# The last sixteen tiles summed by row, with the probabilities as TensorE's weights

### Which function is being tuned?

```python
scores = (Wh @ a1)[:, None] + (We @ a2)[None, :]      # Wh = x @ W, We = ent @ W
e = jnp.where(scores > 0, scores, 0.2 * scores)
e = jnp.where(adj > 0, e, NEG_BIG)
attention = jax.nn.softmax(e, axis=1)
h_prime = attention @ ent + x
return layernorm(x + jax.nn.elu(h_prime))             # no gain, no bias, eps 1e-5
```

### Which lines change?

In the last group (tiles 16 to 31) the operands change places. Each tile's `prob` is taken as weights in four blocks of 128 rows, and the 65 columns of `ent` stream past each block, so that the sums come out with rows on the partitions. The copies to SBUF and the six transposes at the end go, and VectorE reads the sums from PSUM. The scaling of the sums of the first three groups, one VectorE multiply behind the loop before, becomes four ScalarE activations behind tile 26 in the loop; GpSimd's addition of `uniform` waits for these. For that the rescale factors, the turn of the third group, its addition and the scaling of the second group's sums come some tiles earlier. Unused buffers and semaphores are dropped (`numer_end`'s is left out below).

```diff
@@ -41,20 +41,19 @@
 BEFORE_LOOP = 4
 LEVELS_SLOT = (0, 1, 1, 1, 1, 2, 2, 4, 5, 5, 7, 7, 8, 8, 8, 9, 9, 10, 10, 10)
 COLS_AT = (-2, 3, 6, 22)
-RESCALE_AFTER = (-2, 3, 8, 31)
+RESCALE_AFTER = (-2, 3, 8, 24)
 COPY_AFTER = (5, 9, 18)
-TURN_AT = (7, 16, 23)
-TAKE_AT = (10, 18, 27)
+TURN_AT = (7, 16, 20)
+TAKE_AT = (10, 18, 23)
 ENT_AT = -2
 ENT_SUM_AT = 4
 BARE_AT = 26
 UNIFORM_AFTER = 31
-SCALE_AFTER = (19, 23, 11)
+SCALE_AFTER = (19, 19, 26)
 X_LESS_AT = 26
 APART = 5
-TURN_END_AT = (2, 2)
-EXP_FIRST = True
 WARM = 4
+ROWS_FROM = sum(GROUPS[:-1])
 FILL = 2
 FILL_SMALL = 24
 SMALL = 64
@@ -261,16 +259,18 @@
         moments_made = sem("moments_made")
         log_var_made = sem("log_var_made")
         last_sums = sem("last_sums")
-        last_copied = sem("last_copied")
-        last_turned = sem("last_turned")
         last_made = sem("last_made")
         rstd_made = sem("rstd_made")
         centered_made = sem("centered_made")
         centered_by_pool = sem("centered_by_pool")
         y_out_made = sem("y_out_made")
         y_out_by_pool = sem("y_out_by_pool")
-        last_scaled = sem("last_scaled")
-        end_copied = sem("end_copied")
+
+        def columns(c):
+            return slice(c * FE, (c + 1) * FE)
+
+        def end_sums_of(n):
+            return numer[(G - 1 + n) % 2][:, 0:CH * FE].rearrange("p (c f) -> p c f", f=FE)
 
         def tile_of(buf, t, n=1):
             return buf[:, t * N_I:(t + n) * N_I]
@@ -319,7 +319,7 @@
                     nc.gpsimd.tensor_tensor(uniform[:, :, :], bare[:, :].unsqueeze(2).to_broadcast([P, CH, FE]),
                                             ent_sum[:, :].unsqueeze(1).to_broadcast([P, CH, FE]),
                                             ALU.mult).then_inc(uniform_made, 1)
-            pool.wait_ge(last_scaled, 1)
+            pool.wait_ge(scaled_made, (G - 2) * CH)
             pool.wait_ge(uniform_made, 1)
             nc.gpsimd.tensor_tensor(scaled[:, :, :], scaled[:, :, :], uniform[:, :, :], ALU.add).then_inc(uniform_added, 1)
             pool.wait_ge(moments_made, CH // 2)
@@ -503,23 +503,14 @@
             for t in range(TILES - APART, TILES):
                 make_end_z(1, t)
 
-            dve.wait_ge(acc_made, G - 1)
-            dve.wait_ge(rescale_made, G - 1)
-            nc.vector.tensor_tensor(scaled[:, :, :], acc[:, :, :], rescale[:, G - 1, :].unsqueeze(2).to_broadcast([P, CH, FE]),
-                                    ALU.mult).then_inc(last_scaled, 1)
-            dve.wait_ge(sums_turned, G - 1)
-            for n in range(2):
-                dve.wait_ge(last_sums, 1)
-                nc.vector.tensor_copy(numer_sb[:, HALVES[n]], numer[(G - 1) % 2][0:FE, HALVES[n]]).then_inc(last_copied, 1)
-
             def halves_of(n):
                 return slice(n * CH // 2, (n + 1) * CH // 2)
 
             def finish_sums(n):
                 part = halves_of(n)
-                dve.wait_ge(last_turned, n + 1)
+                dve.wait_ge(last_sums, 1)
                 dve.wait_ge(uniform_added, 1)
-                nc.vector.tensor_tensor(acc[:, part, :], (turned, absent)[n][:, 0:CH * FE].rearrange("p (c f) -> p c f", f=FE)[:, part, :],
+                nc.vector.tensor_tensor(acc[:, part, :], end_sums_of(0)[:, part, :],
                                         scaled[:, part, :], ALU.add).then_inc(last_made, 1)
 
             def divide(n):
@@ -554,9 +545,9 @@
             divide(0)
             finish_sums(1)
             find_moments(0)
-            dve.wait_ge(last_turned, 3)
+            dve.wait_ge(last_sums, 2)
             dve.wait_ge(last_made, 2)
-            nc.vector.tensor_tensor(acc[:, CH // 2:CH, :], lev[:, 0:CH // 2 * FE].rearrange("p (c f) -> p c f", f=FE),
+            nc.vector.tensor_tensor(acc[:, CH // 2:CH, :], end_sums_of(1)[:, CH // 2:CH, :],
                                     acc[:, CH // 2:CH, :], ALU.add).then_inc(last_made, 1)
             divide(1)
             find_moments(1)
@@ -660,7 +651,7 @@
                         find_rescale(g)
                     if t == COPY_AFTER[g - 1]:
                         copy_sums(g - 1)
-                    if 2 <= g < G - 1 and t == SCALE_AFTER[g - 1]:
+                    if g >= 2 and t == SCALE_AFTER[g - 1]:
                         scale_sums(g)
                 for n, at in enumerate(LEVELS_SLOT):
                     if at == t:
@@ -673,12 +664,7 @@
                 act.wait_ge(h_made, (n + 1) * CH // 2)
                 nc.scalar.activation(eh[:, part, :], h[:, part, :], ACT.Exp).then_inc(eh_made, 1)
 
-            if EXP_FIRST:
-                exp_half(0)
-            act.wait_ge(last_sums, 2)
-            nc.scalar.copy(numer_end[:, :], numer[G % 2][0:FE, HALVES[1]]).then_inc(end_copied, 1)
-            if not EXP_FIRST:
-                exp_half(0)
+            exp_half(0)
 
             def root(n):
                 part = slice(n * CH // 2, (n + 1) * CH // 2)
@@ -797,34 +783,29 @@
                 pe.wait_ge(prob_made, n + 1)
                 nc.tensor.matmul(numer[0][0:FE, part], ent[:, 0, :], prob[:, 0, part], start=n == 0, stop=False, skip_group_check=True)
 
+            def row_sums(t, bank, blocks, first, last):
+                for c in blocks:
+                    mm = nc.tensor.matmul(bank[:, columns(c)], prob[:, t, c * P:(c + 1) * P], ent[:, t, :],
+                                          start=first and c == blocks[0], stop=last, skip_group_check=True)
+                return mm
+
             def sums(t):
                 g = GROUP_OF[t]
                 if t == START[g] and g >= 2:
                     pe.wait_ge(sums_copied, g - 1)
                 pe.wait_ge(prob_made, done(t))
-                mm = nc.tensor.matmul(numer[g % 2][0:FE, :], ent[:, t, :], prob[:, t, :],
-                                      start=t == START[g], stop=t == START[g + 1] - 1, skip_group_check=True)
-                if t == START[g + 1] - 1:
-                    mm.then_inc(sums_made, 1)
-
-            def turn_end(n):
-                bank, rows = ((turned, numer_sb), (absent, numer_sb), (lev, numer_end))[n]
-                if n == 1:
-                    pe.wait_ge(reached_made, done(G - 1))
-                if n < 2:
-                    pe.wait_ge(last_copied, n + 1)
+                if t >= ROWS_FROM:
+                    row_sums(t, numer[g % 2], range(CH), t == START[g], False)
                 else:
-                    pe.wait_ge(end_copied, 1)
-                for c in range(CH // 2):
-                    at = c + CH // 2 if n == 1 else c
-                    mm = nc.tensor.transpose(bank[:, at * FE:(at + 1) * FE], rows[:, at * P:(at + 1) * P], ident[0:FE, 0:FE])
-                mm.then_inc(last_turned, 1)
+                    mm = nc.tensor.matmul(numer[g % 2][0:FE, :], ent[:, t, :], prob[:, t, :],
+                                          start=t == START[g], stop=t == START[g + 1] - 1, skip_group_check=True)
+                    if t == START[g + 1] - 1:
+                        mm.then_inc(sums_made, 1)
 
             def end_sums(n, t):
-                part = HALVES[n]
                 pe.wait_ge(prob_made, half_done(n, t))
-                mm = nc.tensor.matmul(numer[(G - 1 + n) % 2][0:FE, part], ent[:, t, :], prob[:, t, part],
-                                      start=n == 1 and t == TILES - APART, stop=t == TILES - 1, skip_group_check=True)
+                mm = row_sums(t, numer[(G - 1 + n) % 2], range(n * CH // 2, (n + 1) * CH // 2),
+                              n == 1 and t == TILES - APART, t == TILES - 1)
                 if t == TILES - 1:
                     mm.then_inc(last_sums, 1)
 
@@ -882,13 +863,7 @@
                 end_sums(0, t)
             pe.wait_ge(sums_copied, G - 1)
             for t in range(TILES - APART, TILES):
-                for n in range(2):
-                    if t == TILES - APART + TURN_END_AT[n]:
-                        pe.wait_ge(acc_made, G - 1)
-                        turn_end(n)
                 end_sums(1, t)
-            pe.wait_ge(low_row_made, done(G - 1))
-            turn_end(2)
 
 
 def kernel(x, adj, L0_gnn_entity_embs, L0_gnn_W, L0_gnn_a):
```

More of the change, by code:

```diff
@@ L187, in gat_layernorm @@
         rstd = sb("rstd", [P, CH], F32)
-        numer_end = sb("numer_end", [FE, N_I // 2], F32)
         centered = sb("centered", [P, CH, F], F32)
```

### What did one profiled run look like?

One profiled execution on the slowest core, in us unless ns is written; L12 is line 12 of the kernel. 1 busy time (PEld: TensorE's weight loads), 2 busy tenths in 40 slices (PEclk: granted clock), 3 DMA queues, 4 the chain that ended last, 5 costly groups with the idle time before them and its releaser, 6 DMA issues.

```text
span 67.4 us, 950 instructions; the slowest of 8 cores (65.8 to 67.4 us)
## 1 busy us (share of the span) xinstructions
PE 55.7 (83%) x246; PEld 21.7 (32%) x246; DVE 52.7 (78%) x125; ACT 44.5 (66%) x116; POOL 32.6 (48%) x39
## 2 busy tenths in 40 slices
PE   2947990999995999999999799999999999993000
PEld 1324210266322243334343253322234135561000
DVE  2046459782299996998999994999999999979850
ACT  3400606190985997999995979648959999915220
POOL 5006990000000007999996990089999990212200
PEclk9999999757999999999999999999999999999955
DMA  0889999999999999999962000000000000000001
GB/s 0 166 162 181 225 161 146 129 156 153 168 144 182 153 170 146 182 168 173 156 109 58 20 0 0 0 0 0 0 5 10 0 0 0 0 0 0 27 12 44
DMA packets 2470, 5.74 MB, mean 85 GB/s; under 512 B 352, under 2 KB 1120, under 8 KB 2464
## 3 DMA queue, kind: packets, MB, share of 16 engines
q0 software_dynamic: 1152, 4.19, 40.8%
q1 hardware_dynamic: 1168, 1.34, 9.0%
q10 hardware_dynamic: 144, 0.13, 0.7%
HBM read 9.73 MB, written 0.13 MB: 146 GB/s over the span
## 4 chain that ended last, share of the span: by engine, by line
PE 36%; DVE 22%; issue 13%; DMA 10%; POOL 7%; ACT 5%; SPq 2%; DVEq 1%; POOLq 0%; ACTq 0%
PE numer L805 16%; DMA ent<-ent_rows 10%; POOL m_wall L314 7%; PE numer L826 6%; DVE m_wall L402 5%; DVE z L493 5%; ACT prob L654 3%; PE absent L760 3%; PE top L727 2%; PE numer L699 2%; DVE ent_wa L345 2%; DVE s L351 2%; DVE m_row L370 1%; SPq L284 1%; PE numer L703 1%
## 5 line engine op out<-in xcount | busy, mean ns | idle before, releaser
L314 POOL TENSOR_TENSOR m_wall<-m_row,wall 128x512 bf16<-128x512 bf16 x20 | 25.1, 1290 | 19.8 <-DVE m_row L378 15.6
L805 PE MATMUL numer<-prob,ent 128*65 128x512 f32 x52 | 24.9, 600 | 0.5 <-ACT prob L654 0.5
L654 ACT ACTIVATE prob<-z,s_bias 128x512 f32<-128x512 f32 x26 | 18.0, 718 | 3.7 <-DVE z L493 3.7
L493 DVE SCALAR_TENSOR_TENSOR z<-s1p,s_kink,m_wall 128x512 f32<-128x512 f32 x26 | 18.5, 740 | 1.1 <-POOL m_wall L314 1.0
L582 ACT ACTIVATE thermo<-steps_row,s_next 128x128 bf16<-128x128 bf16 x30 | 9.9, 390 | 2.0 <-DVE s_next L439 2.0
L805 PEld LDWEIGHTS numer<-prob,ent 128*65 128x65 f32 x52 | 6.2, 137 | 11.0 <-ACT prob L654 6.4
L760 PE MATMUL absent<-wall,thermo 128*128 128x512 bf16 x32 | 8.2, 384 | 0.0
L709 PE MATMUL turned<-ent,ones 128*128 128x512 f32 x8 | 5.8, 856 | 1.4 <-DMA ent<-ent_rows 1.4
L359 DVE TENSOR_SCALAR wall<-adj 128x2048 bf16<-128x2048 bf16 x8 | 5.8, 729 | 1.3 <-DMA adj<-adj_t 1.3
L345 DVE TENSOR_TENSOR ent_wa<-ent,aux 128x256 f32<-128x256 f32 (+3 forms) x5 | 2.9, 579 | 4.5 <-DMA ent<-ent_rows 2.4
L304 POOL DMA_DIRECT2D adj<-adj_t x8 | 4.4, 595 | 4.0 <-DMA ent<-ent_rows 4.0
(11 more groups left out here) (112 smaller groups left out, 60.2 us busy)
## 6 DMA issues: line engine op xcount, KB each, us to landing
adj<-adj_t POOLq DMA_DIRECT2D x8, 512.0 KB, 17.0
ent<-ent_rows SPq DMA_DIRECT2D x1, 325.0 KB, 6.7
ent<-ent_rows SPq DMA_DIRECT2D x1, 260.0 KB, 4.5
ent<-ent_rows SPq DMA_DIRECT2D x1, 195.0 KB, 6.7
ent<-ent_rows ACTq DMA_DIRECT2D x1, 130.0 KB, 2.1
ent<-ent_rows SPq DMA_DIRECT2D x1, 130.0 KB, 4.0
xt<-x_t SPq DMA_DIRECT2D x1, 128.0 KB, 6.6
xr<-x_rows SPq DMA_DIRECT2D x1, 128.0 KB, 2.0
```

What stands on the lines that cost most here:

```text
L314: nc.gpsimd.tensor_tensor(m_wall[:, t % YR, :], m_row[:, g % 2, :], tile_of(wall, t), ALU.add).then_inc(m_wall_by_pool, 1)
L493: nc.vector.scalar_tensor_tensor(out=z[:, t % ZR, :], in0=s1p[:, :], scalar=s2_kink[:, t:t + 1], in1=m_wall[:, t % YR, :], op0=ALU.max, op ...
L654: nc.scalar.activation(prob[:, t, :], z[:, t % ZR, :], ACT.Exp, bias=s2_bias[:, t:t + 1]).then_inc(prob_made, 1)
L805: mm = nc.tensor.matmul(numer[g % 2][0:FE, :], ent[:, t, :], prob[:, t, :], start=t == START[g], stop=t == START[g + 1] - 1, skip_group_ch ...
```

### How long did it take before?

| | |
|---|---|
| time, median of 3 runs | 70.23 us (69.17 to 70.9) |
| time of the profiled execution | 69.17 us |
| its span, slowest core | 67.4 us (all cores 65.8 to 67.4 us) |
| granted TensorE clock of that core, mean | 0.948 of full speed |
| PE busy | 55.7 us (83%), 246 instructions |
| PEld busy (weight loads, they overlap PE) | 21.7 us (32%) |
| DVE busy | 52.7 us (78%) |
| ACT busy | 44.5 us (66%) |
| POOL busy | 32.6 us (48%) |

### What was predicted before the run?

TensorE was taken to set the last group's pace, ScalarE and VectorE close behind, with no real loop gain. Removed end work against 1.06 us more on ScalarE summed to -0.55 us: 69.8 us, range 68.6 to 72.5.

### Faster or slower?

Run time went up by 10.3%.

The changed kernel takes 76.22 us (median of 5 runs, 75.95 to 78.07) against 69.98 us before (69.04 to 70.9): a ratio of 1.1025 with a 95% interval of 1.0797 to 1.1253. It is slower by 10%, outside the range that was given. (The ratio compares the fast executions of the two kernels, so it is not the quotient of the medians, 1.09.) The profiled execution took 76.22 us.

The account below looks back on a forecast made before the run.

Parts of the forecast that it names:

- two paces of 0.84 to 0.90 and 0.87 us per tile: Last group on TensorE: 0.87 us per tile before, 0.84 to 0.90 turned around; no real gain in the loop.
- one strong way to a slower end: Last group: streaming does not hide beneath the load, 1.27 us per tile, about 76.5 us; slower by over 2%: 0.27.
- The pace of the row form: Last group on TensorE: eight weight loads per tile, one every 0.105 us, streaming hidden beneath; 0.84 to 0.90 us per tile.
- The end: Behind the loop: copies and transposes go, ScalarE's last prob moves to about 59.9 us, last addition near 61.25 rather than 61.81.
- The moves: Earlier places in the loop: the forecast sum of -0.55 us has no term for them.

### Why was the prediction wrong?

**The main cause of the measured time.** TensorE's granted clock falls from 1.00 to 0.50 in the last group, on some cores of every execution, and a row pass (one block of prob loaded as weights, 65 columns of ent streamed past it) then takes twice as long: 80 passes took 16.09 us on the slowest core, where they take 8.9 us at full clock (0.111 us each). It falls where two things meet. A pass of this row form streams 65 columns (an estimate of 0.055 us, from the 0.434 us of a 512-column pass before) for each load of 128 weight columns (0.111 us). And the moves of the same change, which put ScalarE's scaling, the turn and VectorE's addition at earlier tiles, open waits for prob among these passes: 0.22 us on the slowest core ahead of the fall, and another 0.34 us on cores that kept their clock. Each alone leaves the clock at 1.00 in the last group of the profiled execution, and no core of any of its executions had a mean clock below 0.90: the row form alone took 69.74 us, the moves alone 70.8 us, the kernel before 69.35 us on the same chip. With 128 columns streamed in each pass in place of 65, all else as in the change, the kernel took 70.99 us; with the waits filled by three matmuls of 512 bf16 columns whose result nobody reads it took 70.18 us. And with the row form alone, one scaling of 1.05 us on ScalarE put four tiles earlier was enough to open a wait of 0.46 us and bring the fall back: 77.57 us. How the clock follows from the two, and why cores with the same waits went different ways, stays open.

**The step that failed.** Forecast were 69.8 us, 68.6 to 72.5. The prediction priced every pass at the full clock and compared two paces of 0.84 to 0.90 and 0.87 us per tile as if nothing else could follow from the exchange; measured were 16.09 / 80 = 0.20 us per pass, 1.6 us per tile, on the slowest core. It had not asked what the exchange does to TensorE's clock, nor whether the moves leave TensorE waiting. Its one strong way to a slower end, that streaming would not hide beneath the load (1.27 us per tile, 76.5 us), came near the measured time by coincidence. That mechanism didn't happen: on the cores that kept their clock a tile took 0.89 us, and twice the columns cost 0.05 us in 64 passes.

The Trainium skill, "TensorE: Matmul & The Clock Gate", section "What's actually happening", says that a block "sets K/N based on how busy the PE has been recently", where K of every N clock pulses are let through. By that rule a kernel that leaves TensorE less to do can lose its clock, and the run with the filled waits agrees with it: no core fell, at 70.18 us. But the profile's busy column did not foretell the fall here: on the slowest core it showed 2.00 us of 2.00 in the stretch just ahead of it.

**The pace of the row form: right where the clock holds.** Predicted were 0.84 to 0.90 us per tile from a load every 0.105 us; measured is a load every 0.111 us, 0.89 us per tile. The same page, section "LDWEIGHTS (loading the stationary operand)", gives the columns divided by 1.2 as nanoseconds, 107 ns for 128 columns, and the trace comes near with 111 ns.

**The end: right, but only with the early places put back.** Forecast was a last prob 1.0 us later, through ScalarE's 1.06 us of scaling, and a last addition 0.55 us earlier. With the early places put back and the rest of the change kept, the last prob came 14.26 us behind the start of the last group's passes against 13.27 before (1.0 us later), and the last addition 15.55 us behind it against 16.19 (0.64 us earlier). That kernel took 68.5 us against 70.09, ratio 0.9752 (0.9667 to 0.9837). Of these 1.6 us the timelines place 0.64 behind the start of the group; the profiled core also began the group 0.39 us earlier (45.23 against 45.62 us), and the rest no run took apart.

**The moves: missed.** The prediction took the early places as free. The moves alone cost 1.7% (ratio 1.0172, interval 1.0019 to 1.0325), and on a core of the changed kernel that kept its clock the last addition came 16.69 us behind the start of the passes (62.44 - 45.75), 0.5 us later than before rather than 0.55 earlier. With VectorE's addition of the turned sums ahead of it, its mask addition for three tiles starts later and lasts 1.82 us rather than 1.04; z comes later by it, and ScalarE waits 1.69 us. Lengths of 1.81 to 1.83 us stand in every profiled kernel with the early addition, and 1.04 to 1.05 us in every one without it. GpSimd adds masks at the same time in both cases, and why the length differs no run isolated.

### What carries over to other kernels?

A pass that streams few columns for each weight load was as fast here as a long one and still put TensorE's clock at risk, so after such an exchange look for waits between the passes and at each core's granted clock, before anything else. An engine with a backlog hides its neighbours' delays. Where TensorE had caught up, a piece of work of 1 us moved four tiles earlier on ScalarE made the kernel over 7 us slower than the one before. Putting all the early places back was best (68.5 us); streaming more columns beneath the loads (70.99 us) or filling the waits (70.18 us) saved the clock too, against 76.22 us. Test the parts of a combined change separately and together: here neither half brought the fall (1.0075 and 1.0172 of the time before), and the change without its early places was 2.5% faster than the kernel before.

### What did the runs show of the hardware?

- The clock fell core by core, not by die or chip: 21 of 48 cores over six executions of the changed kernel. Two cores of one execution with the same waits (0.46 and 0.47 us) and the same passes went different ways.
- On the slowest core of the changed kernel the clock did not come back between 52 and 66 us, though TensorE's busy column was full for all of these 14 us.
- The clock did not fall at the wait itself: where one scaling was put four tiles earlier, a wait of 0.46 us ended at 49.10 us, and the clock stood at 1.00 from 50 to 52 us and at 0.55 from 52 to 54 us.
- 128 streamed f32 columns hide beneath a load of 128 f32 weight columns nearly as well as 65 do: 64 passes in 7.71 and 7.66 us.
- The clock can be low early too, on one core and not on another: with 128 columns streamed, core 1 had 0.50 from 13 to 17 us and core 5 of the same execution 1.00.
